# ConvLSTM plus masked bottleneck on one core: the last stage's first pointwise product and its row-b product in 64x64 tiles, and a first tap that waits image by image

### Which function is being tuned?

```python
x = L0(x)      # two ConvLSTM scans over 96 rows, 1x1 projection, batch norm, relu, + x     (8, 48, 96, 96)
# L1, the last stage:
mask        = (conv1x1(x, w_mask) + b_mask >= 0)
mask_dilate = maxpool3x3(mask)
s      = sigmoid(mean(x, (2, 3)) @ w_sal.T + b_sal)          # (8, 288)
vector = s >= top_k(s, 144)[-1]                              # about 144 of 288 hidden channels kept per image
h = relu(bn(conv1x1(x, w_pw1))) * mask_dilate * vector       # first pointwise product, 48 -> 144 channels
h = relu(bn(dwconv3x3(h, w_dw))) * mask * vector             # nine taps
return x + bn(conv1x1(h, w_pw2)) * mask                      # second pointwise product, 144 -> 48
```

### Which lines change?

The first pointwise product of a job is 4 matmuls in 64x64 tiles, for each of the two images output channels 0 to 63 and 64 to 127 apart, into the same two banks. The part of row b in `pw2` is 4 matmuls in 64x64 tiles as well: it takes all 64 lanes of a half as input, with weights that are zero for the lanes of the other pairs, so `wt` has 8 blocks of 48 columns for it and not 4 (made in `gather` by 8 DVE instructions, once 4), and `h2b` is written by 4 activations of 64 lanes, where one had 128 and two had 64. In `taps` the loops over m and x change places, and the first tap waits for the banks of image 0, and halfway through for those of image 1, and not for both ahead of it.

```diff
-W_PRM = W_B2 + 2 * P
+W_PRM = W_B2 + 8 * C + 16
...
-                    for half in range(2):
-                        to = W_B2 + P * turn + 64 * half
+                    for g in range(4):
+                        to = W_B2 + C * (4 * turn + g)
                         nc.vector.tensor_scalar(w[:, to:to + C], ps_tail[:, NPAR * turn + W2:NPAR * turn + W2 + C],
-                                                half_of[:, half:half + 1], None, ALU.mult)
+                                                half_of[:, g:g + 1], None, ALU.mult)
...
                     for half in range(2):
                         own = slice(64 * half, 64 * half + 64)
                         begin(j, half)
-                        for at, x1, count in y_rows(y, own, pair, lo, hi):
-                            mm = nc.tensor.matmul(bank_of(j, half)[:, at:at + count], wt[own, W_A + P * pair:W_A + P * (pair + 1)],
-                                                  x1, start=True, stop=True)
+                        for part in range(2):
+                            to, col = slice(64 * part, 64 * part + 64), W_A + P * pair + 64 * part
+                            for at, x1, count in y_rows(y, own, pair, lo, hi):
+                                mm = nc.tensor.matmul(bank_of(j, half)[to, at:at + count], wt[own, col:col + 64],
+                                                      x1, start=True, stop=True, skip_group_check=True)
                     mm.then_inc(pw1_done, 1)
...
                         pe.wait_ge(relu1_done, 2 * (J + (job(c, k, 1) if s else job_b(0))) + 3)
-                        pe.wait_ge(relu2p_done, 2 * (PU + s) + 1)
                     for tap in these:
                         dy, dx = divmod(tap, 3)
-                        for m in range(2):
-                            for x in range(2):
+                        for x in range(2):
+                            if tap == 0:
+                                at_least(pe, relu2p_done, 2 * (PU + s) + x)
+                            for m in range(2):
                                 to = W_DG + 32 * (9 * (2 * k + x) + tap)
...
-                    for m in range(2):
-                        lane = 32 * ((pair + 2 * m) % HB)
-                        mm = nc.tensor.matmul(to_sums[:, m, 0:NH], wt[lane:lane + 32, W_B2 + P * m:W_B2 + P * (m + 1)],
-                                              h2b[lane:lane + 32, m, :], start=False, stop=True, skip_group_check=True)
+                    for half in range(2):
+                        for m in range(2):
+                            own, to = slice(64 * m, 64 * m + 64), W_B2 + C * (4 * (m ^ (pair // 2)) + 2 * (pair % 2) + half)
+                            mm = nc.tensor.matmul(to_sums[64 * half:64 * half + 64, m, 0:NH], wt[own, to:to + 64],
+                                                  h2b[own, pair // 2, :], start=False, stop=True, skip_group_check=True)
                     mm.then_inc(pw2_done, 1)
...
-                    nc.scalar.activation(h2b[:, 0, :], a[:, 0:NH], ACT.Relu, bias=par(ROW_B, TD), scale=par(ROW_B, SD))
                     for x in range(2):
                         own, to = slice(64 * x, 64 * x + 64), slice(64 * (1 - x), 64 * (1 - x) + 64)
+                        stays, moves = slice(NH * x, NH * x + NH), slice(NH * (1 - x), NH * (1 - x) + NH)
                         col = W_PRB + 2 * x
-                        last = nc.scalar.activation(h2b[to, 1, :], a[own, NH:2 * NH], ACT.Relu, bias=wt[own, col + 1:col + 2],
+                        nc.scalar.activation(h2b[own, x, :], a[own, stays], ACT.Relu, bias=par(ROW_B, TD)[own],
+                                             scale=par(ROW_B, SD)[own])
+                        last = nc.scalar.activation(h2b[to, x, :], a[own, moves], ACT.Relu, bias=wt[own, col + 1:col + 2],
                                                     scale=wt[own, col:col + 1])
                     last.then_inc(relu2_done, 1)
```

More of the change, by code:

```diff
@@ L769, in _ @@
             nc.vector.tensor_reduce(ident32[:], ident.rearrange("p (k c) -> p c k", k=4), AX.X, ALU.add)
-            nc.vector.tensor_reduce(half_of[:], ident.rearrange("p (i h k) -> p h i k", i=HB, h=2), AX.XY, ALU.add)
+            nc.vector.tensor_reduce(half_of[:], ident.rearrange("p (a g k) -> p g a k", a=2, g=4), AX.XY, ALU.add)
             dve.wait_ge(pe_did, marks_pe("places", 0))
@@ L1599, in build @@
             ident32 = own.enter_context(nc.sbuf_tensor("ident32", [P, 32], F32))
-            half_of = own.enter_context(nc.sbuf_tensor("half_of", [P, 2], F32))
+            half_of = own.enter_context(nc.sbuf_tensor("half_of", [P, 4], F32))
             ws = own.enter_context(nc.sbuf_tensor("ws", [P, 2, NG, HG], F32))
```

### Where does the old version spend its time?

How to read it: one execution, slowest core, us unless ns; L and a number is a source line. 1 busy time by engine, 2 the same in 40 slices (tenths; PEclk the granted TensorE clock), 3 DMA queues, 4 the chain that set the end, 5 groups by cost and what they waited for, 6 DMA issues and landing times. The chain is left out here.

```text
span 1706.6 us, 56613 instructions
## 1 busy us (share of the span) xinstructions
PE 1613.0 (95%) x23522; PEld 1253.0 (73%) x23522; DVE 1193.5 (70%) x1989; ACT 1265.0 (74%) x2393; POOL 110.5 (6%) x189
## 2 busy tenths in 40 slices
PE   6999999999999999999999978468999999999996
PEld 6999999999999999999999933134444444444443
DVE  5777777777777777777777767874666666666664
ACT  5888888888888888888888856825555555555563
POOL 3000000000000000000000000000000000000000
PEclk9999999999999999999999989677999999999998
DMA  5666656665666666666666578920233333433334
GB/s 143 165 169 172 167 158 168 171 166 161 166 169 174 174 163 168 169 167 162 170 169 166 147 291 346 386 84 15 62 81 81 81 82 81 81 82 81 81 82 90
DMA packets 96004, 251.47 MB, mean 147 GB/s; under 512 B 22920, under 2 KB 28956, under 8 KB 95772
## 3 DMA queue, kind: packets, MB, share of 16 engines
q1 hardware_dynamic: 84344, 213.56, 43.3%
q0 software_dynamic: 10880, 35.40, 10.2%
q10 hardware_dynamic: 644, 0.49, 0.2%
HBM read 120.74 MB, written 78.79 MB: 117 GB/s over the span
## 5 line engine op out<-in xcount | busy, mean ns | idle before, releaser
L319 PE MATMUL gates<-state,w_high 64*128 64x384 f32 x4608 | 505.7, 338 | 0.0
L319 PEld LDWEIGHTS gates<-state,w_high 64*128 64x128 f32 x4608 | 417.8, 185 | 0.0
L1262 PE MATMUL psd<-shared 32*32 32x384 f32 x10368 | 297.8, 494 | 1.7 <-issue 0.7
L319 PE MATMUL gates<-state,w_low 64*128 64x384 f32 x2304 | 268.5, 338 | 0.0
L1262 PEld LDWEIGHTS psd<-shared 32*32 32x32 f32 x10368 | 162.7, 103 | 132.0 <-issue 77.1
L319 PE MATMUL gates<-x_both,w_high 64*128 64x384 f32 x2304 | 237.5, 338 | 14.3 <-ACT w_high L373 14.3
L378 ACT ACTIVATE sig_f<-gates 48x384 f32<-48x384 f32 x384 | 187.0, 487 | 44.2 <-PE gates L319 39.0
L319 PEld LDWEIGHTS gates<-x_both,w_high 64*128 64x128 f32 x2304 | 207.6, 186 | 14.3 <-ACT w_high L373 14.3
L319 PEld LDWEIGHTS gates<-state,w_low 64*128 64x128 f32 x2304 | 209.5, 186 | 0.0
L1500 DVE SCALAR_TENSOR_TENSOR acc<-shared,acc 128x768 f32<-128x768 f32 x144 | 146.5, 1017 | 80.1 <-ACT acc L1410 76.2
L1500 DVE SCALAR_TENSOR_TENSOR acc<-h,shared,acc 128x768 f32<-128x768 f32 x144 | 146.5, 1018 | 73.3 <-ACT acc L1410 69.4
(11 more groups left out here) (166 smaller groups left out, 1628.1 us busy)
## 6 DMA issues: line engine op xcount, KB each, us to landing
x_taps<-x_both SPq DMA_DIRECT2D x192, 195.5 KB, 3.3
x_raw<-x_steps SPq DMA_DIRECT2D x192, 192.0 KB, 3.2
h_rows<-h_new SPq DMA_DIRECT2D x136, 192.0 KB, 2.7
h_in<-h_rows SPq DMA_DIRECT2D x34, 768.0 KB, 6.4
x_last<-x_both SPq DMA_DIRECT2D x192, 98.0 KB, 3.0
shared<-x_parts SPq DMA_DIRECT2D x24, 768.0 KB, 9.0
out<-z POOLq DMA_DIRECT2D x47, 336.0 KB, 5.9
x_parts<-x_lanes POOLq DMA_DIRECT2D x48, 288.0 KB, 4.2
```

The lines of the kernel that those rows point to most:

```text
L319: return nc.tensor.matmul(gates[p][d][:, m, 0:NH], w[own, n, m, :], moving[own], start=start, stop=stop)
L1262: mm = nc.tensor.matmul(psd[lane:lane + 32, 2 * x + i, 0:NH], wt[own, to:to + 32], h1p[2 * (s % 2) + x][own, dy + 4 * m:dy + 4 * m + 4, dx ...
```

### How fast was the old version?

| what | value |
|---|---|
| median of 3 runs | 1712.84 us |
| profiled execution, its own time | 1708.67 us |
| its span | 1706.6 us |
| outside the span | 2.07 us |
| first instruction of the last stage on PE | 1164.9 us |
| granted clock, mean over the span | 0.971 |
| granted clock in the last stage from 1206 to 1639 us | 1.00 |

### Faster or slower?

The edit saved 1.4% of the run time.

The changed kernel takes 1688.77 us (median of 4 runs, 1683.97 to 1690.08), the kernel before 1713.09 us beside it. The ratio is 0.9861 (95% interval 0.9841 to 0.9880), which on 1712.84 us is 23.8 us less (20.6 to 27.2). The forecast was 18.7 us less and 1694.1 us, with 1690.0 as its lower end: right in sign and in mechanism, too small in size. The measured time lies 1.2 us under that lower end.

What follows compares the result with a forecast made beforehand. PE's own sequence was taken to bound the kernel up to the end of `taps(11, 0)`. The terms 18.6 + 1.0 + 0.4 - 0.6 - 0.7 = 18.7 us, off 1712.84, gave 1694.1 us, range 1690 to 1703.

Steps and rivals of the forecast that it cites:

- What bounds the kernel: Last stage: a microsecond taken from PE's own sequence is a microsecond off the time, if ACT and banks keep up.
- A seam of one shape costs nothing: Between PE steps of the same tile shape: a plain round follows, with no entry or exit cost.
- The rival of dear seams: Seams in a sandwich cost as much as changes of shape, three at 0.15 us: gain 4.9 us, 1707.9 us; chance 0.07.
- Sandwiches, 18.6 us: From one group of taps to the next: 4.30 us becomes 3.72, 0.58 saved in each of 32.
- ACT within a sandwich: ACT frees image 1's banks at 1417.90, PE arrives at 1417.79; the old wait would cost about 0.15 us each.
- what would still stick: PE waiting for ACT despite the split wait: 0.02 us a sandwich, 0.6 us off the gain.
- Twice as many matmuls, and two tiles on the same rows: In a first-product job: more matmuls stream in four tiles at once and cost nothing.
- the rival that they run one behind another: Two tiles on the same rows of a new job don't overlap: 73 us more, 1767 us; chance 0.03.
- `gather`, +0.7 us: DVE's four more instructions on `ps_tail`, at the stage's end: 0.7 us more, once.
- Sum, 18.7 us: Whole kernel: sandwiches, single jobs and row b saved, less sticking and `gather`: 18.6 + 1.0 + 0.4 - 0.6 - 0.7.
- The offset of the profiled run: The profiled execution lies 4.2 us under the median of the runs, a difference taken to stay.
- the likeliest case: The forecast's own case for the whole kernel, spanning 1690.5 to 1697.5 us; chance 0.75.

Runs made afterwards that it cites:

- A: The first pointwise product alone in 64x64 tiles, put into the kernel before: 1705.63 us, ratio 0.9955.
- B: The row-b part alone in 64x64 tiles, with its activations and weights, put into the kernel before: 1707.10 us, ratio 0.9970.
- C: The taps' loop order and the split wait alone, put into the kernel before: 1708.10 us, ratio 0.9977.
- before_look: The kernel before without an edit, profiled once more for the clock in chunk 0 of the last stage: 1710.13 us, one run.
- joined: The changed kernel with one single job of the first product moved from between taps to right behind the fourth pair's row-b part: 1682.96 us, ratio 0.9832.
- pw1_alone: The kernel before with only the first pointwise product in 64x64 tiles: 1705.63 us, ratio 0.9955.
- pw1_shift: pw1_alone with 128 semaphore increments added on PE ahead of the last stages: 1703.18 us, ratio 0.9959 against the kernel before.
- old_wait: The changed kernel with the first tap waiting for both images' banks ahead of it, loops in the new order: 1696.17 us, ratio 0.9906 against the kernel before.

### Why was the prediction wrong?

The mechanism was right; the step that failed is the sum of 18.7 us. It took off 0.7 us for `gather` and 0.6 us for PE waiting on ACT, neither of which showed, and had no term for time outside the regular chunks; and the range was too tight at its lower end.

- *What bounds the kernel.* Right. What was taken from PE's sequence came off the time; a chunk went from 42.93 to 41.00 us with PE busy throughout.
- *A seam of one shape costs nothing.* Right, three times a sandwich, behind semaphore waits too. The rival of dear seams is out. The edits don't simply add: a regular chunk falls by 0.80 us with A, 0.66 with B, 0.02 with C, which is 1.48 of the 1.93 together. A and B together free a third seam (row b to the next job, 0.16 a sandwich, about 0.47 a chunk), but without C they fall by 1.40 and not 1.93, since the wait for ACT takes that back.
- *Sandwiches, 18.6 us.* 4.30 to 3.71 for 4.30 to 3.72, a hundredth too little saved in each, 0.3 us in all.
- *ACT within a sandwich.* Right in its place, and nearly in size: the old wait costs 0.18 us a sandwich, 0.15 was forecast. The 0.6 us left for what would still stick was not there, since the eight matmuls of image 0 cover 0.35 us and not 0.1. So C is worth nothing alone in the chunks and some 6 us beside A and B (11 x 0.53 by the chunks, 6 to 7 by the ratios).
- *Twice as many matmuls, and two tiles on the same rows.* Free; the rival that they run one behind another is refuted by the new job itself, 0.97 us for two rounds. The Trainium skill (TensorE: Matmul & The Clock Gate, Part 3, The mechanism) has weights load beside running matmuls only when the row group differs; the trace of the changed kernel differs, as `pw1_b` did: the job's matmuls start from 1404.35, and eight weight loads, each row group's four among them, lie between 1404.35 and 1404.56.
- *`gather`, +0.7 us.* The term that was wrong in kind: DVE takes 0.7 us longer, but the stage's first job does not wait for it, and the profiles show no difference beyond their spread.
- *Sum, 18.7 us.* This is the step that failed. By the terms as measured, eleven regular chunks give 11 x 1.93 = 21.2 us and `gather` nothing. The forecast had 11 x 1.79, less 0.7 and without a term for the rest; of the 0.14 a chunk between the two, 0.06 is what was left for sticking, 0.03 the sandwiches, and the rest has no place. Both measured intervals (20.6 to 27.2 and 19.9 to 26.2 us) hold 21.2 and leave out 18.7. But 21.2 would have made 1691.6 us, still inside the range: the mis-sized terms miss the gain, and only what lies outside the regular chunks, or the spread of the runs, takes the time below 1690. The largest part that the sum had no term for is time that PE loses without a wait: beyond ten regular chunks the three profiles of before spent 3.9, 3.7 and 6.1 us, those of after 2.9, 2.5 and 4.4, on average 1.3 less (the split jobs are in both, so this is stalls). With clocks alike (before_look against the three of after) the stage shrank from 541.5 to 517.0 on average, 24.5 us, of which 19.3 in regular chunks, 3 in stalls of that one profile against these, 1.1 in chunk 0 and 1.2 behind the ten; one sandwich of 0.59 stands in each of these last two.
- *The clock.* 2.6 us of chunk 0 came and went between executions of one program. Two of three profiles of before had them, none of after, and of all kernels none with edit B. How often either kernel has them in timed runs is open, and so is how much of the 23.8 us is due to it.
- *The offset of the profiled run.* I took the profiled execution, 4.2 us under its median, as if that would stay. The profiled one of after lies 0.9 under its own. Since I subtracted from the median, this cost nothing, but it told how far executions of one program lie apart (1705.3 to 1718.1 us), and the range of 7 us for the likeliest case took no account of it.

### What carries over to other kernels?

Read TensorE's pace from the starts of rounds: a change of tile shape shows as an entry and an exit, and an interruption of a group pays both twice, 0.33 us here (joined). Steps that stand together in one shape cost their columns alone, even with semaphore waits between them; so first group steps by shape, then ask which wait ends next, since the engine that empties the banks had 0.48 us to spare here (1417.90 to 1418.38) and lost it. Before a range is given, look at how far executions of one program lie apart, and count time lost in no wait as a term of its own.

### What did the runs show of the hardware?

- A group of matmuls can stand still for want of instructions, here with steps of 0.4 to 2.1 us between two starts that are otherwise nearly all under 0.25; such places lie whole blocks of instructions apart (127.5 matmul records with their loads), move when instructions are added far ahead of them, and are a cost of a program's layout and not of its logic. Comparing single profiles of two kernels mixes this in: pw1_alone lost some 8 us in ten chunks beyond regular ones of 42.13, pw1_shift 3.
- The list of waits can miss a wait of 0.12 to 0.18 us per place (old_wait), since the modelled end of the matmul ahead covers it; the chain and the starts show it.
- Tiles that use the same rows of the array run together: two 64x128 tiles on different rows have rounds of 0.32 us for 384 columns, four 64x64 tiles, two on each half of the rows, have the same 0.32 (L1285 and L1303 above).
